# A new order of steps on all engines of a language-model tower, and one-hot row picks in its last batch

### What is the reference?

```python
def reference(x, ...):
    h = tok(x)                       # (16, 512, 256): four tables, four projections, times 16
    h = h + attn(layernorm(h))
    h = h + mixture_of_depths(layernorm(h))

def attn(x):                         # QK = 64, GROUP = 64, H = 512
    x = ln(x, ln1_w, ln1_b)
    qk, v, g = silu(x @ Wqk.T + bqk), silu(x @ Wv.T + bv), silu(x @ Wg.T + bg)
    quad_q, lin_q, quad_k, lin_k = map(rope, heads(qk * gamma + beta))
    a = relu(quad_q @ quad_k.T / 64 + bias) ** 2        # inside each group of 64
    kv = lin_k.T @ v / n                                # over the whole sequence
    return ln((g * (a @ v + lin_q @ kv)) @ Wo.T + bo, ln2_w, ln2_b)

def mixture_of_depths(y):
    scores = y @ w_router
    top, idx = top_k(scores, 256)
    out = gelu(y[idx] @ W1 + b1) @ W2 + b2
    return y.at[idx].add(sigmoid(top) * out)
```

### Which lines change?

The order of the steps is changed on TensorE, ScalarE and VectorE. The row transposes alternate between banks 7 and 0, and the four value tiles go to banks 2, 3, 5 and 7. The second copy of kv_hi is taken from the first copy in SBUF, and the low half waits for the first copy alone. `take_out` is split into `gate_out` and `split_gated`. For the last batch the selected rows are no longer transposed from `sel`: y is split into two halves, each tile's ranks are compared with the numbers 0 to 255 (`slots`, loaded with the late constants), and 16 products of y with these one-hot matrices give the transposed rows. The last batch's scatter and load of `sel` remain, for the result. After the last step, the last two of the four parts of batch 14's ff2 stand behind the score transposes of batch 15. Waits of the reordered steps and the last step's order are in the diff; new semaphores and the helpers' new parameters are left out.

```diff
...
-LATE = [("cos", SEQ), ("sin", SEQ)]
+LATE = [("slots", TOP), ("cos", SEQ), ("sin", SEQ)]
 COLUMNS = [("ident", P), ("ln1_w0", 1), ("head_gain", 4), ("head_bias", 4), ("ln1_w", DC), ("ln1_b", DC),
...
-        ident, ln1_w0, head_gain, head_bias, ln1_w, ln1_b, b_qk, b_g, b_1, cos, sin = (
+        ident, ln1_w0, head_gain, head_bias, ln1_w, ln1_b, b_qk, b_g, b_1, slots, cos, sin = (
             const(name) for name, _ in COLUMNS)
...
+
+        y_split = [x[:, :, :].rearrange("p c n -> p (c n)").rearrange("p (t d) -> p t d", d=D) for x in zT]
+        picks = [rowsT[t // 2][:, t % 2, 0:TOP] for t in range(TILES)]
         ties = sb("ties", [P, 2 * SEQ - P], mybir.dt.bfloat16)
...
         FIRST_ROWS, FIRST_H = (0, 5, 6, 7), (1, 2)
+        ROWS_BANK, V_BANK = (7, 0, 7, 0), (2, 3, 5, 7)
         WARMING = 16
...
             root(2, BATCHES - 1)
+            scatter(BATCHES - 1)
             put_final(BATCHES - 2)
-            scatter(BATCHES - 1)
             put_final(BATCHES - 1)
...
                     after(sc, "out_ps", b - 1)
-                    done(sc.activation(v[:, t, :], ps[:, 2 + t % 2, :], ACT.Silu), "v")
+                    done(sc.activation(v[:, t, :], ps[:, V_BANK[t], :], ACT.Silu), "v")
...
                 done(sc.activation(kv[0][:, :], ps[:, 3, :], ACT.Copy), "kv_hi")
-                done(sc.activation(kv[1][QK:P, :], ps[0:QK, 3, :], ACT.Copy), "kv_hi")
+                after(sc, "kv_hi", b, 0)
+                done(sc.activation(kv[1][QK:P, :], f32(kv[0][0:QK, :]), ACT.Copy), "kv_hi")
...
                 v_hi(b, (2, 3))
+                take_gate(b, 0)
                 lq_hi(b)
-                take_gate(b, 0)
                 take_gate(b, 1)
+                take_lk(b)
                 if not first:
...
                     make_base(b - 1)
-                take_lk(b)
+                if more:
+                    rows_hi(b + 1, 0)
                 take_gate(b, 2)
...
                 if more:
-                    rows_hi(b + 1, 0)
+                    rows_hi(b + 1, 1)
                 take_kv(b)
+                gated_hi(b, 0)
+                if more:
+                    take_h(b + 1, 0)
+                    rows_hi(b + 1, 2)
+                gated_hi(b, 1)
                 if not first:
                     switch_table(ACT.Gelu_apprx_tanh)
-                if more:
-                    rows_hi(b + 1, 1)
-                gated_hi(b, 0)
-                if more:
-                    rows_hi(b + 1, 2)
-                    take_h(b + 1, 0)
-                gated_hi(b, 1)
                 if more:
...
                     take_h(b + 1, 1)
-                gated_hi(b, 3)
+                    gated_hi(b, 3)
                 if last:
                     take_ys(b - 1)
+                    gated_hi(b, 3)
                     for g in range(FC // 2):
...
                     hid_hi(b - 1, 0)
+                    gelu(b - 1, 1)
                 make_z(b + 1, 0)
                 if not first:
-                    gelu(b - 1, 1)
                     hid_hi(b - 1, 1)
                 zT_hi(b + 1, 0)
-                make_z(b + 1, 1)
                 if not first:
...
                     hid_hi(b - 1, 2)
+                make_z(b + 1, 1)
+                zT_hi(b + 1, 1)
+                if not first:
                     gelu(b - 1, 3)
-                zT_hi(b + 1, 1)
                 switch_table(ACT.Silu)
...
             make_y(BATCHES - 1, 1)
+            after(sc, "y", BATCHES - 1)
+            after(sc, "gate_ps", BATCHES - 1)
+            sc.activation(y_split[0], y, ACT.Copy).then_inc(s_y_hi, 1)
             router_tanh(BATCHES - 1)
...
             def split_kv(b):
-                after(ve, "kv_hi", b)
+                after(ve, "kv_hi", b, 0)
                 done(ve.tensor_tensor(kv[1][0:QK, :], ps[0:QK, 3, :], f32(kv[0][0:QK, :]), ALU.subtract), "kv_lo")
...
-            def take_out(b, e):
+            def gate_out(b, e):
                 after(ve, "out_ps", b, e)
...
+
+            def split_gated(b, e):
                 after(ve, "gated_hi", b, e)
...
                     split_lo("o", w_o, raw_o)
-                split_v(b, (0, 1))
+                split_v(b, (0,))
                 if not first:
                     scores(b - 1, 0)
+                split_v(b, (1,))
+                if not first:
                     scores(b - 1, 1)
+                if not first and not second:
+                    result(b - 2)
                 rope(b, 1)
...
                         split_half_lo("w1", c, both(w_1, lambda x: x[:, c:c + 1, :]), raw_1[c])
-                if not first and not second:
-                    result(b - 2)
-                split_v(b, (2, 3))
+                split_v(b, (2,))
+                if not first:
+                    count_higher(b - 1, (0,))
+                split_v(b, (3,))
+                if not first:
+                    count_higher(b - 1, (1, 2, 3))
+                    make_weight(b - 1)
+                    make_slot(b - 1)
+                take_lk(b)
+                take_quad(b)
                 split_lq(b)
-                take_quad(b)
-                if not first:
-                    count_higher(b - 1, (0, 1))
-                take_lk(b)
-                if not first:
-                    count_higher(b - 1, (2, 3))
-                    make_slot(b - 1)
-                    make_weight(b - 1)
                 if more:
...
                 mask_quad(b)
+                if more:
+                    rows_lo(b + 1, 1)
                 split_kv(b)
-                if more:
-                    rows_lo(b + 1, 1)
-                take_out(b, 0)
+                gate_out(b, 0)
+                gate_out(b, 1)
+                split_gated(b, 0)
                 if more:
                     rows_lo(b + 1, 2)
-                take_out(b, 1)
+                gate_out(b, 2)
+                if more:
+                    h_stats(b + 1, 0)
+                split_gated(b, 1)
                 if more:
                     rows_lo(b + 1, 3)
-                    h_stats(b + 1, 0)
-                take_out(b, 2)
-                if more:
-                    if not first:
-                        take_ys(b - 1)
+                gate_out(b, 3)
+                if more and not first:
+                    take_ys(b - 1)
+                split_gated(b, 2)
+                if more:
                     h_stats(b + 1, 1)
-                take_out(b, 3)
+                split_gated(b, 3)
                 if first:
...
                 if last:
+                    take_ys(b - 1)
                     wo_stats(b, 0)
-                    take_ys(b - 1)
                     wo_stats(b, 1)
+                    split_hidden(b - 1, 0)
                     tail2(b, 0)
-                    split_hidden(b - 1, 0)
                     tail2(b, 1)
-                    for g in (1, 2, 3):
-                        split_hidden(b - 1, g)
+                    split_hidden(b - 1, 1)
+                    split_hidden(b - 1, 2)
                     return
...
                 wo_stats(b, 0)
+                zT_lo(b + 1, 0)
                 if not first:
                     split_hidden(b - 1, 1)
-                zT_lo(b + 1, 0)
                 wo_stats(b, 1)
...
                 zT_lo(b + 1, 1)
-                tail2(b, 0)
+                tail2(b, 0, pairs=2)
                 if not first:
                     split_hidden(b - 1, 3)
-                tail2(b, 1)
...
             scores(BATCHES - 1, 1)
-            result(BATCHES - 2)
-            count_higher(BATCHES - 1, range(TILES))
+            split_hidden(BATCHES - 2, 3)
+            ve.wait_ge(s_y_hi, 1)
+            ve.tensor_tensor(y_split[1], y, f32(y_split[0]), ALU.subtract).then_inc(s_y_lo, 1)
+            after(ve, "h_ps", BATCHES - 1)
+            for t in range(TILES):
+                count_higher(BATCHES - 1, (t,))
+                after(ve, "rank", BATCHES - 1, t)
+                ve.tensor_scalar(picks[t], slots, rank[:, t:t + 1], None, ALU.is_equal).then_inc(s_pick, 1)
             make_slot(BATCHES - 1)
             make_weight(BATCHES - 1)
+            result(BATCHES - 2)
             take_ys(BATCHES - 1)
...
-            def rows_T(b, t, bank=0):
+            def rows_T(b, t, bank=None):
                 pe.wait_ge(gathered[t], (b + 1) * 16)
-                if t == 0:
-                    after(pe, "gate", b - 1, 2)
-                elif bank == 0:
-                    after(pe, "rows_lo", b, t - 1)
+                if bank is None:
+                    bank = ROWS_BANK[t]
+                    if t == 0:
+                        after(pe, "v", b - 1)
+                    elif t == 1:
+                        after(pe, "gate", b - 1, 2)
+                    else:
+                        after(pe, "rows_lo", b, t - 2)
                 for c in range(EC):
...
                     if t >= 2:
-                        after(pe, "v", b, t - 2)
+                        after(pe, "act", b - 2, 2 * t + 1)
```

(150 more changed lines are left out.)

### Where does the old version spend its time?

One profiled execution on the slowest core, in us unless ns is written; L12 is line 12 of the kernel. 1 busy time (PEld: TensorE's weight loads), 2 busy tenths in 40 slices (PEclk: granted clock), 3 DMA queues, 4 the chain that ended last, 5 costly groups with the idle time before them and its releaser, 6 DMA issues.

```text
span 884.5 us, 16306 instructions
## 1 busy us (share of the span) xinstructions
PE 798.8 (90%) x5249; PEld 698.4 (79%) x5249; DVE 609.7 (69%) x1558; ACT 583.4 (66%) x1079; POOL 301.2 (34%) x335
## 2 busy tenths in 40 slices
PE   8677899999999999999999999998999999998725
PEld 6466697887979797888879798887979788886725
DVE  4777768586776859687676858676675958766531
ACT  3845768585766859585776859576685858576222
POOL 3213225244343415234342415234341424434030
PEclk9899899999999999999999999999999999999968
DMA  6211202212131212213120211213121221312030
GB/s 187 101 49 32 75 25 66 72 38 101 32 107 22 81 36 66 72 32 107 32 94 25 71 55 43 95 32 107 28 79 31 67 71 32 107 32 104 4 107 13
DMA packets 25582, 55.94 MB, mean 63 GB/s; under 512 B 3862, under 2 KB 12630, under 8 KB 25561
## 3 DMA queue, kind: packets, MB, share of 16 engines
q0 software_dynamic: 9920, 32.88, 12.3%
q1 hardware_dynamic: 15640, 22.80, 8.1%
HBM read 26.21 MB, written 29.46 MB: 63 GB/s over the span
## 4 chain that ended last, share of the span: by engine, by line
PE 31%; DVE 24%; ACT 22%; issue 15%; POOL 4%; DMA 2%; ACTq 0%; POOLq 0%; DVEq 0%; SPq 0%
PE ps L273 7%; PE ps L275 7%; PE ps L274 7%; DVE stats L771 5%; ACT rec L525 3%; DVE gate L885 3%; ACT gate L566 3%; DVE gate L889 3%; ACT scaled L550 3%; DVE v_or_gated_lo L873 2%; ACT v_or_gated_hi L599 2%; POOL rstd L398 2%; DVE gate L871 2%; ACT lq_hi_hi L605 2%; PE ps L1079 2%
## 5 line engine op out<-in xcount | busy, mean ns | idle before, releaser
L398 POOL TENSOR_TENSOR rstd<-arg,neg_half 128x4 f32<-128x4 f32 x48 | 56.4, 1176 | 297.4 <-DVE arg L782 297.4
L599 ACT ACTIVATE v_or_gated_hi<-gate 128x512 fp32r<-128x512 f32 x64 | 40.4, 632 | 109.2 <-DVE gate L871 109.2
L273 PE MATMUL ps<-ys_hi,w_hi 128*128 128x256 f32 x256 | 73.4, 287 | 7.5 <-DVE ys_lo L819 7.4
L389 POOL DMA_INDIRECT rows<-in_table,ids_now x68 | 69.5, 1022 | 19.1 <-issue 18.3
L873 DVE TENSOR_TENSOR v_or_gated_lo<-gate,v_or_gated_hi 128x512 fp32r<-128x512 f32 x64 | 44.4, 693 | 44.7 <-ACT v_or_gated_hi L599 44.7
L273 PE MATMUL ps<-w_o_hi,v_or_gated_hi 128*128 128x256 f32 x256 | 73.6, 288 | 0.0
L274 PE MATMUL ps<-w_o_hi,v_or_gated_lo 128*128 128x256 f32 x256 | 73.6, 287 | 0.0
L576 ACT ACTIVATE act<-ps,early 128x256 f32<-128x256 f32 x128 | 52.8, 463 | 31.2 <-PE ps L275 27.9
L275 PE MATMUL ps<-w_o_lo,v_or_gated_hi 128*128 128x256 f32 x256 | 73.2, 286 | 0.0
L1164 PE MATMUL ps<-w_hi,hid_hi 128*128 128x256 f32 x256 | 71.5, 279 | 1.7 <-DVE hid_lo L824 1.7
L1204 PEld LDWEIGHTS ps<-attnT,v 128*128 128x128 f32 x512 | 68.2, 194 | 5.7
(11 more groups left out here) (169 smaller groups left out, 2629.5 us busy)
## 6 DMA issues: line engine op xcount, KB each, us to landing
sel<-by_rank SPq DMA_DIRECT2D x16, 514.0 KB, 3.6
out<-rec SPq DMA_DIRECT2D x16, 512.0 KB, 2.9
rec<-in_w_w SPq DMA_DIRECT2D x4, 512.0 KB, 6.8
rows<-in_table,ids_now POOLq DMA_INDIRECT x68, 3.8
by_rank<-rec,slot POOLq DMA_INDIRECT x64, 2.8
v<-in_w_v SPq DMA_DIRECT2D x1, 512.0 KB, 3.4
v<-in_w_g SPq DMA_DIRECT2D x1, 512.0 KB, 4.4
late<-in_late SPq DMA_DIRECT2D x1, 512.0 KB
```

The source lines that it names most:

```text
L273: eng.matmul(o, lhs[0], rhs[0], start=start, stop=False, skip_group_check=shared)
L389: pool.indirect_dma_start(rows[:, t, 0:ROW], None, a["table"], bass.IndirectOffsetOnAxis(ap=ids_now[:, t:t + 1].bitcast(mybir.dt.uint32), ...
L398: done(pool.tensor_tensor(rstd[i][:, :], arg[i][:, :], neg_half[:, :], ALU.pow), f"rstd{i}")
L599: done(sc.activation(gated[0][:, e, :], gate[:, e, :], ACT.Copy), "gated_hi")
```

### What were the times without the change?

| | |
|---|---|
| median of 3 runs | 886.13 us (885.12 to 887.68) |
| profiled execution | 886.27 us, span 884.5 us |
| mean granted TensorE clock | 0.974 |
| TensorE matmul busy | 798.8 us, 90% of the span |
| VectorE busy | 609.7 us, 69% |
| ScalarE busy | 583.4 us, 66% |
| GpSimd busy | 301.2 us, 34% |

### Did it help?

Faster: a run takes 5.5% less time than it did.

The changed kernel takes 838.42 us (median of 4 runs, 835.92 to 839.34) against 886.37 us for the kernel before: a ratio of 0.9454, 95% interval 0.943 to 0.9479, 48 us less. The prediction was 867 us with a range down to 854.

A forecast was written before the change was run, and what follows sets the result against it. The prediction took TensorE to bound the loop over batches and a serial path to bound the end: 886.1 - 10 (loop) - 9 (end) + 0.5 (constants) = 867.6, say 867 us, range 854 to 880.

The forecast's parts named there:

- the loop's term: Loop over batches: half of the 20.2 us of largest named waits goes net, 10 us less.
- the halving: Loop: most of 20.2 us of waits goes, part returns as new waits; net half, 10 us less.
- which waits would go: Loop, TensorE: most of the waits for kv_lo (9.9 us), low half of ys (5.4), gate before row transposes (4.9).
- one for lk behind the rank counts: Loop, VectorE: all four rank counts now precede the lk split, a new wait; no separate size given.
- one behind the result and the rope: Loop: the result waits for ff2 ahead of the second rope, a new wait; no separate size given.
- The tail: Serial path at the end: one-hot products and moved ff2 together, 9 us less.
- 8 from the one-hot products: End: scatter and reload leave the path to the selected rows, ending at 852.7 instead of 860.93, some 8 us earlier.
- 1 from moving half of ff2 behind the score transposes: End: half of the last-but-one ff2 moves behind the score transposes, about 1 us more gained.
- The ten products behind the last comparison: End: ten products left after the last comparison take 2.1 us, at 0.21 us each.
- the split of y ahead of the counts: End: split of y, twice that of ys (0.70 us), adds about 1.4 us ahead of the comparisons.
- the longer load of constants: Start of the kernel: the longer load costs perhaps 0.5 us.
- The other side: Loop: kvs waits for lk, quad for rope, 1.5 us per batch, 21 us, giving 898 us; slower chance 0.09.

### Why was the prediction wrong: the idle time of TensorE was read too small?

The change reordered the steps of a software-pipelined loop on all engines, split the hand-overs, and replaced the last batch's scatter and reload by one-hot products. 867 us was forecast, 19 us less; 838.4 us was measured, 48 us less.

**Main cause: short stops of TensorE in the loop.** The sum of its stops, each measured as the time by which two products start further apart than is usual for their shape, fell from 4.99 to 2.75 us a body. That is 2.24 of the 2.49 us by which the body fell (50.35 to 47.86 us). All that lies ahead of the last batch's first product, fifteen bodies and the start, became 39.1 us shorter. In all of eight versions of the kernel, whose bodies lie between 47.85 and 50.90 us, the body less its stops is 45.0 to 45.4 us.

**The step that failed: the size of the loop's term.** The forecast took the table of waits (20.2 us in 13 batches from the three largest) as what could be won, and half of it as won, 10 us; 39.1 us came. Three errors are in it. First, the halving: the idle time that the profile itself notes fell by 4.03 us in four bodies, 1.0 us a body or 15 us in fifteen, and not 10. Second, and larger, the table holds only the part of a wait that lasts longer than the recorded end of the product before it. A product of 256 columns is recorded as 0.28 us and the next one can start after 0.12, so 0.16 us of a stop counts as busy: one stop of 0.26 us before the third value tile showed no idle time at all, and one of 0.83 us at kv showed 0.59. Over the same four bodies, with the same products, TensorE's busy time fell by 5.67 us, 1.4 us a body or 21 us in fifteen. Third, the product behind a stop was itself followed about 0.1 us late, which no wait shows; the sums above hold it. Of the 20.2 us, moreover, 3.5 stood in the last batch and not in the loop. The Trainium skill's page "Perfetto Trace Analysis", section "Identifying the Most-Contended Engine", says that the busy share of the products is no good measure of how close TensorE is to its roofline, because they are pipelined, and takes the share of peak arithmetic and the busy share of the weight loads instead. The traces agree in that the products' busy share said too much: it was 96% in four bodies before, where the stops alone are 10% of a body; the weight loads were busy 169.9 of 200.8 us before, 85%, and 169.3 of 191.1 us after, 89%.

**What was right in it: which waits would go.** The wait for kv (0.77 us a body) and the wait for the gate ahead of the row transposes (0.54) left the loop.

**What came back.** The forecast named two new waits, one for lk behind the rank counts and one behind the result and the rope. The first came, small: TensorE stands still 0.30 us in every body ahead of the products that make kv, until VectorE, which now does all four rank counts first, has the low half of lk, and loses 0.1 us more behind it. The table of the products' waits does not show it, for the reason given above; that of the weight loads does, 6.3 us in eleven bodies. No stop of the second kind stands out in the loop. Not forecast were the wait for the low half of the rows ahead of an embedding product, 0.40 us at one place where 0.30 and 0.14 stood at two, and the wait for ys, which grew from 0.47 to 0.59.

**Which part carries it.** No single one. By place, the stops that went are 0.77 us a body at kv, 0.54 at the first row transpose, 0.32 at the projection (low halves of gated), 0.28 at the third value tile, 0.24 at the transposes of the selected rows and 0.22 at the start of the next body; against them stand the 0.30 for lk and 0.12 more for ys. So kv, the largest, is about a third of the 2.24 us. Undoing parts does not measure these shares. In the changed kernel, the old hand-over of kv costs 19.8 us, the low halves of gated directly behind their products 18.6 us, the row transposes in one bank 8.3 us, and all of these together 45.1 us (with the values back in two banks, which alone made no difference: 836.4 us, the intervals overlap). Each cost is that of an old order beside the other engines' new one: at kv the stop came back as 1.54 us instead of 0.77, as ScalarE now copies a row transpose ahead of kv; the joined halves brought a stop of 1.83 us ahead of the third embedding product, where it had been 0.14 us before and is 0.40 after. That the steps must fit across engines is shown for these; what remains of the new order without them gains nothing (a body of 50.90 us against 50.35).

**The tail: right in sum, by terms that cancelled.** 9 us was forecast, 8 from the one-hot products and 1 from moving half of ff2 behind the score transposes; 8.7 us was measured. That the sum fits is luck. The products saved 9.3 us: from the score transposes to the selected rows 7.6 us instead of 16.9, as the four scatters, their landing and the reload (2.7 and 3.7 us in the run with the old tail) no longer stand in the path. The ten products behind the last comparison took 1.47 us instead of the 2.1 forecast, since they started 0.12 us apart and not 0.21; the split of y ahead of the counts held them up by 0.75 us instead of 1.4, as it ran beside the transposes. The move of ff2 gave 2.6 us. Against them stands a cost of 2.9 us that was not forecast: with the old tail alone put back the kernel took 850.7 us, 12.3 us more, and in that run the last batch needs 61.0 us from its first product to the score transposes, where the kernel before needs 58.1. TensorE's noted waits are 11.0 us there against 9.1, mostly 3.5 instead of 1.7 us ahead of ff2 and 2.6 instead of 1.5 ahead of ff1, and the mean granted clock is 0.89 against 0.94. Which of the last step's reordered pieces causes this was not tested.

**The start.** The forecast 0.5 us for the longer load of constants did not show: the first batch's first product starts at 27.6 us after and at 27.9 before.

**The other side.** The slower outcome rested on 1.5 us a batch of new waits behind the ranks and the rope, 21 us in all. The mechanism was real for lk, but 0.4 us a body, some 6 us in fifteen.

### What carries over to other kernels?

On TensorE, measure a stop from start to start of its products against their usual distance, and not from the busy share or the waits table: here the page showed 1.8 us idle a body of 50.2 where 5.0 us stood still, and a new stop of 0.3 us in every body did not stand in the table of the products' waits. The table of the weight loads' waits named it, in every one of eleven bodies, and is the quicker look. In a loop that one engine bounds, its hand-overs (copy, low half, product) are worth filling with independent pieces (four here at kv, where two left a stop of 0.77 us), and the other engines have to be put into the order in which that engine asks; here part of such a reordering made the body longer than none did. Where a scatter to DRAM and a reload serve only to choose rows at the end of a program, comparing ranks with slot numbers and multiplying takes the round trip off the path, 9.3 us here.

### What did the runs show of the hardware that was not expected?

A stop costs TensorE about 0.1 us beyond itself: the product behind it was followed after 0.33 to 0.34 us where 0.23 is usual (456.93 to 457.26, 439.00 to 439.34 us before), and after 0.23 us where there was no stop (435.48 to 435.71 after). A stop is not the only thing that does it: behind products of 128 columns, with no stop, a step of 0.31 us is on record too (436.75 to 437.06 after).

In the last batch the granted clock is lower behind idle time. The first products of ff1 start 0.21 us apart in both kernels, behind 15.1 and 1.5 us of waiting before, and behind 1.5 us after. The one-hot products ran at the full clock (0.12 us apart, granted clock 1.00 from 806 to 812 us), with TensorE busy 4.6 of those 6 us; from 812 to 818 us it was 0.72. So the one-hot path did not keep the clock up for ff1.
